# A last stage re-plumbed: early loads of the middle x, other sums, other token layout, and earlier ids for the scatters

### What does this kernel compute?

```
x = x + layernorm(mixer(layernorm(x)))            # the "middle x"
h = layernorm(x)
top_v, top_i = top_k(h @ router_weight.T + router_bias, 4)
routing = softmax(top_v) at top_i, 0 elsewhere
gate = minimum(h @ wg[e].T + bg[e], 7);  up = clip(h @ wu[e].T + bu[e], -7, 7)
out_e = ((up + 1) * gate * sigmoid(1.702 * gate)) @ wd[e].T + bd[e]
x = x + layernorm(sum over e of routing[e] * out_e)
```

### What does the change do?

Four things change. The number of tiles becomes the largest that the token counts can need, 143 instead of 144. The id and weight words of a choice are written (`write_meta`) ahead of the state product of that slot instead of behind it, and so is their wait for the scatters of the choice before. The middle x of all 16 batches is loaded into buffers of its own, one batch behind every eighth tile of the expert phase. And in the last stage a partition holds four neighbouring tokens, so that what it loads of a batch is one run of HBM; GpSimd adds the rows 0 and 1 of a token (except in the last batch) and TensorE sums three operands; ScalarE normalises from PSUM by a scale and a shift that GpSimd prepares; ScalarE's scale and VectorE's statistics run a batch ahead of the normalising; the loop is written out.

In the diff the old lines of `Combine` are left out; they stand in the kernel above.

```diff
 GATE_MAX, SIG_SCALE = 7.0, 1.702
 TILE = 256
 REGION = TOKENS + TILE
-NT = TOKENS * TOPK // TILE + NE
+NT = (TOKENS * TOPK + NE * (TILE - 1)) // TILE
 ROW = 3 * DM + 4
 ID, WEIGHT = 3 * DM // 2, 3 * DM // 2 + 1
 NO_TOKEN = 1 << 20
...
                 nc.gpsimd.tensor_scalar(m3[:], m3[:], -1.0, None, ALU.mult
                                         ).then_inc(S["m3_ready"], 1)
+            def write_meta(b, p, k):
+
+                words = rows[:].bitcast(U32)[:, p]
+                if k == 0:
+                    pool.wait_ge(S["rows_ready"], b + 1)
+                    pool.wait_ge(S["slots_ready"], b + 1)
+                    pool.wait_ge(S["rc_ready"], b + 1)
+                    pool.sem_inc(S["passed"], 1)
+                    nc.gpsimd.tensor_copy(words[:, :, ID], idb[:]).then_inc(S["meta"], 1)
+                else:
+                    pool.wait_ge(S["sc_done"], b * 256 + 64 * k)
+                    pool.sem_inc(S["passed"], 1)
+                    nc.gpsimd.tensor_scalar(words[:, :, ID], words[:, :, ID], 1, None,
+                                            ALU.add).then_inc(S["meta"], 1)
+                nc.gpsimd.tensor_tensor(words[:, :, WEIGHT].bitcast(F32), ex[:, p, :, k],
+                                        rc[:, p], ALU.mult).then_inc(S["meta"], 1)
+                if k == TOPK - 1:
+                    pool.wait_ge(S["meta"], b * META + 2)
+                    pool.sem_inc(S["passed"], 1)
+                    nc.gpsimd.tensor_scalar(idb[:], idb[:], TOPK * L, None, ALU.add
+                                            ).then_inc(S["meta"], 1)
+
             def scatter(b, p, k, j):
-                words = rows[:].bitcast(U32)[:, p]
                 if j == 0:
-                    if k == 0:
-                        pool.wait_ge(S["rows_ready"], b + 1)
-                        pool.wait_ge(S["slots_ready"], b + 1)
-                        pool.wait_ge(S["rc_ready"], b + 1)
-                        pool.sem_inc(S["passed"], 1)
-                        nc.gpsimd.tensor_copy(words[:, :, ID], idb[:]).then_inc(S["meta"], 1)
-                    else:
-
-                        pool.wait_ge(S["sc_done"], b * 256 + 64 * k)
-                        pool.sem_inc(S["passed"], 1)
-                        nc.gpsimd.tensor_scalar(words[:, :, ID], words[:, :, ID], 1, None,
-                                                ALU.add).then_inc(S["meta"], 1)
-                    nc.gpsimd.tensor_tensor(words[:, :, WEIGHT].bitcast(F32), ex[:, p, :, k],
-                                            rc[:, p], ALU.mult).then_inc(S["meta"], 1)
-                    pool.wait_ge(S["meta"], b * META + 2 * k + 2)
+                    pool.wait_ge(S["meta"], b * META + 2 * k + 2 + (k == TOPK - 1))
                     pool.sem_inc(S["passed"], 1)
-                    if k == TOPK - 1:
-                        nc.gpsimd.tensor_scalar(idb[:], idb[:], TOPK * L, None, ALU.add
-                                                ).then_inc(S["meta"], 1)
                 c = j * TOPK + k
                 nc.gpsimd.indirect_dma_start(
                     rows_d, bass.IndirectOffsetOnAxis(ap=slu[:, p, c:c + 1], axis=0),
-                    words[:, j, :], None).then_inc(S["sc_done"], 16)
-                if j == 0 and k == TOPK - 1:
-                    pool.wait_ge(S["meta"], (b + 1) * META)
-                    pool.sem_inc(S["passed"], 1)
+                    rows[:].bitcast(U32)[:, p, j, :], None).then_inc(S["sc_done"], 16)
             def scatter_wide(b, p):
...
             def batch(b, p):
                 for n in range(NS):
+                    if n % JT == 0 and not early(b, 2):
+                        write_meta(b - 2, p, n // JT)
                     scaled_state(b, n)
                     if n == 0 and late(b, 1):
                         pool.wait_ge(S["silu_ready"], NB)
...
                 sp.dma_start(xr[:].bitcast(U32)[:, u], rows_d[bass.ds(row, TILE), :].rearrange(
                     "(p s) c -> p s c", s=2)).then_inc(rows_in[u], 16)
-            schedule(sp, tile)
+            for t in range(NT):
+                tile(t, t % RING)
+                if t % RING == RING - 1 and t // RING < NB:
+                    combine.load_xm(sp, t // RING)
             combine.sync(sp)
         @block.gpsimd
...
                         oob_is_err=False).then_inc(y_out[u % 4], 16)
             schedule(pool, tile)
+            combine.gpsimd(pool)
         @block.scalar
         def _(act):
...
 class Combine:
     SETS = 4
     def __init__(self, nc, ctx, keep, yk_d, x1_d, out, sums, scattered, sums_free):
...
         SETS = self.SETS
         self.yk = sb("yk", [P, SETS, JT, TOPK, DM])
...
+        self.xm = sb("xm", [P, NB, JT, DM])
         self.nrm = sb("nrm", [P, 2, JT, DM])
         self.res = sb("res", [P, 2, JT, DM])
...
+        self.st, self.mv = sb("stc", [P, 4, JT, 6]), sb("mvc", [P, 4, JT, 2])
+        self.lnv, self.rr = sb("lnvc", [P, 4, JT]), sb("rrc", [P, 4, JT])
+        self.mr = sb("mrc", [P, 4, JT])
         self.yk_in = [sem(f"yk_in{q}") for q in range(SETS)]
...
+        self.xm_in = sem("xm_in")
         self.stored = [sem(f"cstored{q}") for q in range(2)]
...
+        (self.pair_ready, self.sum_ready, self.st_ready, self.v_ready, self.l_ready, self.r_ready,
+         self.mr_made, self.mr_ready, self.n_ready, self.res_ready, self.passed2) = (
+            sem(n) for n in ("pair_ready", "sum_ready", "st_ready", "cv_ready", "cl_ready",
+                             "cr_ready", "cmr_made", "cmr_ready", "cn_ready", "res_ready",
+                             "passed2"))
+    def load_xm(self, sp, c):
+        sp.dma_start(self.xm[:, c], self.x1_d[c].rearrange("(p j) c -> p j c", p=P)
+                     ).then_inc(self.xm_in, 16)
     def sync(self, sp):
...
+        for q, y_out in enumerate(self.scattered):
+            sp.wait_ge(y_out, 32 * len(range(q, NT, 4)))
+        for c in range(NB):
+            u = c % self.SETS
+            if c >= self.SETS:
+                sp.wait_ge(self.sum_ready, c - self.SETS + 1)
+            sp.dma_start(self.yk[:, u].rearrange("p j k c -> p (j k c)"),
+                         self.yk_d[c * L * TOPK:(c + 1) * L * TOPK, :].rearrange(
+                             "(p r) c -> p (r c)", p=P)).then_inc(self.yk_in[u], 16)
+    def gpsimd(self, pool):
+        nc = self.nc
+        def pair(c):
+            u = c % self.SETS
+            pool.wait_ge(self.yk_in[u], 16 * (c // self.SETS + 1))
+            nc.gpsimd.tensor_tensor(self.yk[:, u, :, 0], self.yk[:, u, :, 0], self.yk[:, u, :, 1],
+                                    ALU.add).then_inc(self.pair_ready, 1)
+        def shift(c):
+            q = c % 4
+            pool.wait_ge(self.r_ready, c + 1)
+            if c >= 4:
+                pool.wait_ge(self.n_ready, c - 3)
+            nc.gpsimd.tensor_tensor(self.mr[:, q], self.mv[:, q, :, 0], self.rr[:, q], ALU.mult
+                                    ).then_inc(self.mr_made, 1)
+            pool.wait_ge(self.mr_made, c + 1)
+            nc.gpsimd.tensor_scalar(self.mr[:, q], self.mr[:, q], -1.0, None, ALU.mult
+                                    ).then_inc(self.mr_ready, 1)
+        for c in range(3):
+            pair(c)
+        for c in range(NB):
+            shift(c)
+            if c + 3 < NB - 1:
+                pair(c + 3)
     def tensor(self, pe):
         nc, ident = self.nc, self.keep["ident"]
         for done, count in self.sums_free:
             pe.wait_ge(done, count)
...
+        for c in range(NB):
+            u = c % self.SETS
+            alone = c == NB - 1
+            if alone:
+                pe.wait_ge(self.yk_in[u], 16 * (c // self.SETS + 1))
+            else:
+                pe.wait_ge(self.pair_ready, c + 1)
+            if c >= self.SETS:
+                pe.wait_ge(self.n_ready, c - self.SETS + 1)
             for k in range(TOPK):
...
+                if k != 1 or alone:
+                    last = nc.tensor.matmul(
+                        self.sums[u].rearrange("p (j c) -> p j c", j=JT), ident[:],
+                        self.yk[:, u, :, k, :], start=(k == 0), stop=(k == TOPK - 1))
             last.then_inc(self.sum_ready, 1)
...
     def scalar(self, act):
         nc = self.nc
...
+        def scale_of(c):
+            q = c % 4
             act.wait_ge(self.v_ready, c + 1)
+            if c >= 4:
+                act.wait_ge(self.mr_ready, c - 3)
             nc.scalar.activation(self.lnv[:, q], self.mv[:, q, :, 1], ACT.Ln,
                                  bias=self.keep["eps_col"][:]).then_inc(self.l_ready, 1)
             act.wait_ge(self.l_ready, c + 1)
             nc.scalar.activation(self.rr[:, q], self.lnv[:, q], ACT.Exp, scale=-0.5
                                  ).then_inc(self.r_ready, 1)
+        def normal(c):
+            u, q, r = c % self.SETS, c % 2, c % 4
+            act.wait_ge(self.mr_ready, c + 1)
+            if c >= 2:
+                act.wait_ge(self.res_ready, c - 1)
```

(87 more changed lines are left out.)

### Where does the old version spend its time?

One profiled execution on the slowest core, in us unless ns is written; L12 is line 12 of the kernel. 1 busy time (PEld: TensorE's weight loads), 2 busy tenths in 40 slices (PEclk: granted clock), 3 DMA queues, 4 the chain that ended last, 5 costly groups with the idle time before them and its releaser, 6 DMA issues. The chain is left out here.

```text
span 1729.5 us, 27434 instructions
## 1 busy us (share of the span) xinstructions
PE 1444.7 (84%) x7081; PEld 834.9 (48%) x7081; DVE 1459.0 (84%) x2106; ACT 1061.4 (61%) x2135; POOL 1246.0 (72%) x1060
## 2 busy tenths in 40 slices
PE   3588888888888898898888988772499999999966
PEld 1233334333333343343333433331499999999822
DVE  3699999999999999999999999995377777777747
ACT  2765775766767757667677576544366666766601
POOL 3166688888888888898888888887476767667700
PEclk9699999999999999999999999996699999999989
DMA  6122222232322222322323223224244444444378
GB/s 74 56 74 72 80 97 91 83 117 79 109 90 101 96 93 84 116 78 109 95 99 104 83 85 109 72 81 133 83 117 119 115 114 122 117 117 118 102 269 289
DMA packets 139305, 183.52 MB, mean 106 GB/s; under 512 B 47683, under 2 KB 113999, under 8 KB 130966
## 3 DMA queue, kind: packets, MB, share of 16 engines
q1 hardware_dynamic: 108054, 133.75, 25.0%
q0 software_dynamic: 21504, 42.26, 7.1%
q10 hardware_dynamic: 9600, 5.79, 1.1%
HBM read 127.21 MB, written 56.60 MB: 106 GB/s over the span
## 5 line engine op out<-in xcount | busy, mean ns | idle before, releaser
L759 POOL TENSOR_TENSOR hc<-hs_wd,cs_bd 128x1024 f32<-128x1024 f32 x256 | 604.4, 2363 | 85.8 <-DVE hs_wd L937 53.7
L937 DVE TENSOR_TENSOR_SCAN hs_wd<-dA,pD 128x1024 f32<-128x1024 f32 x256 | 585.0, 2285 | 7.8
L1254 PE MATMUL pY<-hc,ident 128*128 128x512 f32 x1024 | 514.8, 622 | 1.8 <-POOL hc L759 0.9
L1498 POOL DMA_INDIRECT expert_out<-yo,xr x288 | 286.5, 995 | 129.5 <-issue 99.7
L926 DVE TENSOR_TENSOR pD<-du,pB 128x1024 f32<-128x1024 f32 x256 | 313.9, 1226 | 31.0 <-PE pB L1245 7.1
L1254 PEld LDWEIGHTS pY<-hc,ident 128*128 128x128 f32 x1024 | 199.9, 199 | 194.8 <-issue 184.2
L817 POOL DMA_INDIRECT expert_rows<-rows,slu x224 | 226.2, 1010 | 83.1 <-issue 37.0
L569 ACT ACTIVATE dA<-delta,a_neg 128x512 f32<-128x512 f32 x256 | 182.6, 713 | 140.0 <-DVE hs_wd L937 73.6
L1559 DVE TENSOR_SCALAR ut<-pU,bu 128x256 f32<-128x256 f32 x288 | 126.3, 480 | 110.8 <-PE pU L1627 110.2
L572 ACT ACTIVATE dA<-delta,a_neg 128x511 f32<-128x511 f32 x256 | 181.0, 707 | 0.0
L1643 PE MATMUL pO<-hs_wd,it 128*128 x1152 | 175.4, 288 | 0.0
(11 more groups left out here) (215 smaller groups left out, 2030.4 us busy)
## 6 DMA issues: line engine op xcount, KB each, us to landing
cs_bd<-c_rows SPq DMA_DIRECT2D x64, 1024.0 KB, 4.6
xr<-expert_rows SPq DMA_DIRECT2D x144, 194.0 KB
yk<-expert_out SPq DMA_DIRECT2D x16, 1024.0 KB, 8.1
expert_out<-yo,xr POOLq DMA_INDIRECT x288
xa<-in_L_attn_x_dram SPq DMA_DIRECT2D x16, 256.0 KB, 2.9
xb<-in_L_attn_x_dram SPq DMA_DIRECT2D x16, 256.0 KB, 3.3
x_mid<-x1s SPq DMA_DIRECT2D x16, 256.0 KB, 2.5
xm<-x_mid SPq DMA_DIRECT2D x16, 256.0 KB, 5.3
```

The costliest lines, as they stand in the source:

```text
L759: nc.gpsimd.tensor_tensor(hc[:, n % RING].rearrange("p (h l) -> p h l", h=HALF), hs[:, n % RING].rearrange("p (h l) -> p h l", h=HALF), cs ...
L937: nc.vector.tensor_tensor_scan(hs[:, n % RING], dA[:, n % RING], pD[:], 0.0, ALU.mult, ALU.add).then_inc(S["h_done"], 1)
L1254: last = mm(pY[:, h * L:(h + 1) * L], ident[:], hc[:, n % RING, h * L:(h + 1) * L], start=(n == 0), stop=(n == NS - 1))
L1498: nc.gpsimd.indirect_dma_start(yk_d, bass.IndirectOffsetOnAxis(ap=ids[:, u, sx, ID:ID + 1], axis=0), yo[:, u % 4, sx, :], None, bounds_che ...
```

### How long did it take before?

| what | value |
| --- | --- |
| median of 3 runs | 1735.1 us (1734.65 to 1736.41) |
| the profiled execution | 1731.26 us, its span 1729.5 us |
| busy: TensorE, VectorE, ScalarE, GpSimd | 84%, 84%, 61%, 72% of the span |
| mean granted TensorE clock | 0.949 of full speed |
| moved by DMA | 183.52 MB, mean 106 GB/s |
| load of expert rows in the last stage | 16 x 1024 KB, median 8.1 us from issue to landing |

### Faster or slower?

The kernel now needs 1.4% less time.

The kernel after takes 1709.3 us (median of 4 runs, 1708.78 to 1712.5) against 1735.76 us of the kernel before beside it; the ratio is 0.9857, with a 95% interval of 0.9844 to 0.987. On the 1735.1 us of before this is a gain of 24.8 us (22.6 to 27.1), to 1710.3 us, where 17 were forecast.

A forecast was written before the change was run, and what follows sets the result against it. It took VectorE to bound the mixing phase, TensorE the expert phase and transfers the last stage. Savings of 2.8 + 8.2 + 4 + 2 = 17 us took 1735.1 us to 1718, range 1710 to 1724.

The forecast's parts named there:

- the last stage: Final stage, held to be bound by transfers at about 385 GB/s: 8.2, 4 and 2 us expected; its tail stays.
- the tile: Expert phase: TensorE never free, 2.76 us a tile; 143 in place of 144 save one pitch, 2.8 us.
- a hand-over out of GpSimd's path, which has slack there, so I give it nothing: Token-mixing phase, bound by VectorE: writing the ids ahead of GpSimd's state product gains 0 us.
- The strongest way to the other side: Mixing phase: early ids make the product wait for earlier scatters, 56 times 0.5 us, 28 us; 1746 us; chance of slower 0.03.
- The middle x out of the stage: Twelve batches' loads, 3.15 MB, move into the expert phase's mostly idle queues: 8.2 us at 385 GB/s.
- The queue's wait for results: Near the final stage's start, loads stand behind the first result, a hole of about 5 us; about 4 us back.
- The longer runs: Final stage: longer runs of a partition may help the transfer rate by another 2 us.

### Why was the prediction right in its sign and short by a third?

**The main cause of the gain.** The change gains 24.8 us. Its new last stage with the early loads of the middle x, everything else as before, made the kernel 12.5 us faster (9.5 to 15.6); the early ids alone made it 9.2 us faster (5.7 to 12.7). The rest, 3.1 us, the intervals don't tell from nothing; a tile's pitch is 2.76 us. The forecast of 17 us, 1718 us, had the last stage and the tile nearly right in sum, and the ids wrong. The measured time came out at the lower edge of the range of 1710 to 1724 us: 1710.3 by the ratio, 1709.3 by its median.

**The step that failed: "a hand-over out of GpSimd's path, which has slack there, so I give it nothing".** That GpSimd has slack is true. With the ids of only the first three choices written early, GpSimd's idle time before its products rose from 36.4 to 62.0 us in 850 us, and the kernel gained nothing; it took 5.9 us longer.

What failed is the conclusion that VectorE, which bounds the phase, doesn't see GpSimd, since no wait for it stands in the rows. The wait was inside a busy row, and in one that the prediction did not read: the scan and the product fill 708 of the 940 us that it looked at. `delta`, one instruction of VectorE a batch with two float32 operands in SBUF, takes 1.2 us when no GpSimd product runs beside it; in the kernel before it took 3.1 to 3.3 us in 11 of 12 batches, because GpSimd's product of a state began 0.1 to 0.3 us ahead of it, and it ended 1.09 us after that product. With the ids written early, the two scatters that stand ahead of this product no longer wait for them and start 1.07 us sooner, the product starts about 1.2 us ahead of `delta`, and the row of `delta` is 2.3 us long.

Summed over the 16 executions, `delta` took 46.0 us before, 34.6 with the ids early (kernel 9.2 us faster) and 51.2 with the first three early (5.9 us slower). The mixing phase follows these sums: the first scatter of the expert phase came at 1246.5 us in the mean of three kernels with 46.0 us, at 1235.7 in the mean of six with 34.5 to 34.6, and at 1251.6 with 51.2. A part comes back as waits of VectorE for TensorE, from 300 to 1240 us 2.9 us in the mean of these kernels. With the ids of the fourth choice alone early, the kernel took 4.7 us less (2.1 to 7.1); its runs lie between 1720.8 and 1734.3 us, only the shortest was traced (`delta` 35.6 us), and what sets the others apart is open.

The Trainium skill states the exclusion in "SBUF — State Buffer", section "SBUF: two separate sides": an operation of VectorE with two inputs in SBUF and a GpSimd operation that reads SBUF exclude each other for the whole instruction, and the one that starts first goes first. The traces agree: `delta`, with two SBUF operands, waits out the product; the one time in the kernel before that the product came clearly second, 0.8 us behind, it took 2.64 in place of 2.36 us; and VectorE's own product, which has one operand in PSUM, keeps its 1226 ns beside it. At some 0.1 us the recorded starts don't tell which came first: with the first three ids early the product's row starts 0.12 us behind that of `delta`, and it still went first. The row of `delta` itself starts 0.09 us before the end of the row ahead of it on VectorE (614.58 and 614.67).

**The strongest way to the other side did not come.** It had the early ids stretch the mixing phase by GpSimd's waits for earlier scatters, to 1746 us; with all of them early the kernel was 9.2 us faster. The kernel with only the first three early was 5.9 us slower, by where the product then meets `delta`: its first scatter of the fourth choice waits for one instruction more than before, 0.26 us, and the product behind it comes as much later.

**The last stage: forecast 14.2 us, measured 12.5 alone.** The sum held, its terms did not; that it held is luck, since its three terms measured smaller and a fourth was missing.
- The middle x out of the stage was given 8.2 us, its 3.15 MB at 385 GB/s. Loaded late again in the new kernel, it cost 5.7 us by the ratio and 3.2 in the traces of the stage. With fewer bytes the queues no longer bound the whole stage: its end runs at some 310 GB/s, behind stores of 4.5 us (median) and two result buffers.
- The queue's wait for results was given 4 us. Taken out of the kernel before alone, with the same bytes, it gave 2.9 us (1.0 to 5.0), 1.9 in the trace. The hole of 5 us closed, but the queues were the bound afterwards, at an unchanged 385 GB/s, and their loading queue, which had stood 36.8 us behind results, now stood 26.4 in place of 9.3 us behind sums.
- The longer runs were given 2 us. With the old layout the new kernel took 1709.75 us, 0.7 more by the ratio, which the intervals don't tell from nothing. The Trainium skill's "DMA: Bandwidth & Descriptors", section "Specifications", gives 512 bytes as the smallest transfer that reaches the line rate; the traces nearly agree, with some 395 GB/s for runs of 2 KB and 512 bytes against some 410 for 8 KB and 2 KB. The layout was put back only where the middle x is loaded early and the queues are not full to the end. With the middle x late they carried 410 to 419 GB/s in the new stage against 383 to 387 in the old one without its wait (74.6 and 81.3 us for the same 24.15 MB), and no run parts the layout's share of that from that of the other changes.
- The sum on GpSimd got no price. With all four rows summed on TensorE again the new kernel took 3.6 us longer by the ratio (3.9 in the trace), with intervals that just overlap: the first sums come 3.43 us apart instead of 2.57, and the queues' rate dips to 214 GB/s in the middle of the stage, where it stayed at 355 or more.

What each part gives depends on the others. Put back under the new pipeline, with the middle x late, the queue's wait cost 17.7 us, more than the whole stage gained. Normalising on ScalarE was not tried alone.

**The tile: forecast 2.8 us.** From the first to the last scatter, five runs with 143 tiles took 400.2 to 401.2 us and six with 144 took 401.7 to 403.0: 1.6 us less in the mean. The pitch of 2.76 us is right (1394.11 to 1396.87 after); what gives part of it back was not pursued, and no run had the one tile less alone.

### What carries over to other kernels?

A bounding engine's busy time is not all work: compare the mean of a row with that of other rows of the same shape, and where it is two or three times as long, look at what runs beside it before calling another engine's timing free. An instruction moved on an engine with slack can still move the bound by shifting what it collides with, so price a reordering by the timeline at the collision, and expect little to count: here 0.25 us a batch did. When bytes are taken out of a transfer-bound stage, the gain is capped by the next bound, so ask what the stage's end waits for then.

### What was not expected of the hardware?

- `delta` (128x1024, two float32 operands) ended 1.08 to 1.10 us behind GpSimd's product in all eleven traces wherever the product went first, whether its own row was 1.43 or 3.65 us long; alone it took 1.2 us.
- With no stop in the queue, the rate was 385 GB/s with runs of 2 KB and 512 bytes in loads and stores (the kernel before without the wait), some 395 with the same runs and the middle x out of the way (the new kernel with the old layout), and some 410 to 420 with the long runs.
- Before its product VectorE waits 2.2 to 2.8 us for TensorE, where 1.1 to 1.3 are usual, in none to three batches of an execution; with the same mixing code the first scatter fell at 1244.50, 1246.36 and 1248.64 us. What sets these was not looked into.
